# Two pairs of edge groups a turn in TensorE's adjacency loop, block counts rounded up to even

### What is the reference?

```python
deg = jax.ops.segment_sum(jnp.ones_like(dst, dtype=h.dtype), dst, num_segments=n)
norm = jnp.clip(deg, 1.0, None) ** (-0.5)
...
agg = jax.ops.segment_sum(x[src], dst, num_segments=h.shape[0])
```

### Which lines change?

The end of each block's span is computed from a visit count rounded up to an even number (`halves_c` is the count plus one, halved; `count_c` twice that). A block with an odd count gets one more visit, of the pair after its last one or of padding; its edges that don't fall into the block give no one in the one-hot tiles. The last span still ends at a multiple of 8. TensorE's loop runs over half the numbers and handles two slots a turn; GpSimd's and VectorE's loops keep their form.

```diff
-    VISITS = NB * EP + RING
+    VISITS = NB * (EP + 1) + RING
...
-                end = pe.value_load(spans[0:1, n, 0:1], min_val=n + 1, max_val=VISITS)
+                end = pe.value_load(spans[0:1, n, 0:1], min_val=2 * n + 2, max_val=VISITS) // 2
...
-                with pe.Fori(begin, end) as v:
-                    pe.wait_ge(hot_ready, v + RING + 1)
-                    for h in range(2):
-                        slot = hot[:, bass.ds(v % RING, 1), h, :].rearrange("p s d -> p (s d)")
-                        mm = nc.tensor.matmul(bank("adj", n)[:, 0:KEY], slot[:, KEY:HOT], slot[:, 0:KEY],
-                                              start=False, stop=False, skip_group_check=True)
-                    mm.then_inc(hot_used, 1)
+                with pe.Fori(begin, end) as half:
+                    for two in range(2):
+                        pe.wait_ge(hot_ready, half * 2 + (RING + 1 + two))
+                        for h in range(2):
+                            slot = hot[:, bass.ds(half % (RING // 2) * 2 + two, 1), h, :].rearrange("p s d -> p (s d)")
+                            mm = nc.tensor.matmul(bank("adj", n)[:, 0:KEY], slot[:, KEY:HOT], slot[:, 0:KEY],
+                                                  start=False, stop=False, skip_group_check=True)
+                        mm.then_inc(hot_used, 1)
...
-            nc.vector.tensor_scalar(count_c, count_c, 1.0, None, ALU.max).then_inc(counts_ready, 1)
+            link(nc.vector.tensor_scalar(count_c, count_c, 1.0, None, ALU.max))
+
+            link(nc.vector.tensor_tensor(ends_c[:, 0:1], ends_c[:, 0:1], count_c, ALU.subtract))
+            link(nc.vector.tensor_scalar(halves_c, count_c, 1.0, None, ALU.add))
+            link(nc.vector.tensor_scalar(halves_c, halves_c, 1, None, ALU.arith_shift_right))
+            link(nc.vector.tensor_scalar(count_c, halves_c, 2.0, None, ALU.mult))
+            nc.vector.tensor_tensor(ends_c[:, 0:1], ends_c[:, 0:1], count_c, ALU.add).then_inc(counts_ready, 1)
```

More of the change, by code:

```diff
@@ L138, in gnn_lstm_kernel @@
         count_c = staging(1, NB)
+        halves_c = staging(1, NB).bitcast(I32)
         ends_f = staging(NB, 1)
@@ L500, in _ @@
             for n in range(NB):
-                end = pool.value_load(spans[0:1, n, 0:1], min_val=n + 1, max_val=VISITS)
+                end = pool.value_load(spans[0:1, n, 0:1], min_val=2 * n + 2, max_val=VISITS)
                 back = pool.value_load(spans[0:1, n, 1:2], min_val=-VISITS, max_val=EP)
@@ L1074, in _ @@
             dve.wait_ge(spans_ready, 3)
-            last_round = dve.value_load(rounds[0:1, 0:1], min_val=NB // RING + 1, max_val=VISITS // RING)
+            last_round = dve.value_load(rounds[0:1, 0:1], min_val=2 * NB // RING + 1, max_val=VISITS // RING)
             one_hot(0, 1)
```

### What did one profiled run look like?

The page is one execution under the profiler, slowest core; times in us unless marked ns, Lnnn a source line. Parts: engine busy times, 40 slices in busy tenths (PEclk is TensorE's granted clock), DMA queues, the critical chain, the costliest instruction groups (busy, mean ns, idle before and its releaser), DMA issues.

```text
span 1115.4 us, 14872 instructions
## 1 busy us (share of the span) xinstructions
PE 963.0 (86%) x4971; PEld 554.6 (50%) x4971; DVE 637.3 (57%) x1084; ACT 446.8 (40%) x872; POOL 308.3 (28%) x478
## 2 busy tenths in 40 slices
PE   3699878799999999999982999999998889987761
PEld 1244323355544444444471655677775557765440
DVE  4876876600021332222227999944449996678993
ACT  4635413100031000122238667732236664457781
POOL 2322102200021000000007555532225555455550
PEclk8799778899999999999995999999999999999996
DMA  5200010000004000011117000000000000000002
GB/s 157 92 1 1 1 38 10 2 1 1 1 0 152 1 1 1 29 38 38 38 75 303 1 1 1 1 1 1 1 1 1 1 1 1 1 1 1 1 1 93
DMA packets 10348, 30.34 MB, mean 27 GB/s; under 512 B 556, under 2 KB 744, under 8 KB 10025
## 3 DMA queue, kind: packets, MB, share of 16 engines
q1 hardware_dynamic: 10281, 29.42, 7.4%
HBM read 16.62 MB, written 12.80 MB: 26 GB/s over the span
## 4 chain that ended last, share of the span: by engine, by line
PE 60%; DVE 15%; issue 7%; POOL 7%; ACT 6%; DMA 2%; SPq 1%; POOLq 0%; DVEq 0%; ACTq 0%
PE ps L772 18%; PE ps L752 12%; DVE arena L1194 6%; PE ps L683 6%; PE ps L702 6%; PE ps L574 5%; DVE arena L1207 4%; PE ps L625 4%; POOL arena L524 3%; ACT arena L949 3%; PE ps L589 3%; PE ps L707 3%; PE ps L690 3%; DMA arena<-in_x 2%; POOL arena L541 2%
## 5 line engine op out<-in xcount | busy, mean ns | idle before, releaser
L772 PE MATMUL ps<-arena 128*128 128x312 bf16 (+1 forms) x3072 | 429.9, 298 | 69.3 <-DVE arena L1194 42.4
L772 PEld LDWEIGHTS ps<-arena 128*128 128x128 bf16 x3072 | 290.4, 97 | 208.8 <-DVE arena L1194 74.2
L524 POOL TENSOR_TENSOR arena<-arena 128x313 f32<-128x313 f32 (+1 forms) x160 | 121.5, 760 | 488.8 <-ACT arena L950 488.8
L1194 DVE TENSOR_TENSOR arena<-arena,ps 128x1252 f32<-128x1252 f32 (+1 forms) x144 | 206.6, 1435 | 86.5 <-PE ps L772 86.5
L949 ACT ACTIVATE arena<-arena 128x939 f32<-128x939 f32 (+1 forms) x160 | 157.5, 984 | 189.9 <-DVE arena L1194 189.8
L1207 DVE TENSOR_TENSOR_SCAN arena<-arena 128x313 f32<-128x313 f32 (+1 forms) x160 | 157.0, 981 | 11.6 <-POOL arena L524 11.5
L752 PE MATMUL ps<-arena 128*128 128x512 f32 (+1 forms) x384 | 134.6, 512 | 0.0
L752 PEld LDWEIGHTS ps<-arena 128*128 128x128 f32 x384 | 72.3, 189 | 61.3 <-issue 61.1
L625 PE MATMUL ps<-arena 125*128 x208 | 67.1, 442 | 27.2 <-DVE arena L1070 21.4
L1069 DVE TENSOR_SCALAR arena<-arena 125x500 bf16<-125x500 int16 x208 | 71.8, 345 | 25.2 <-PE ps L625 22.4
L960 ACT ACTIVATE arena<-arena 128x313 f32<-128x313 f32 (+1 forms) x160 | 73.2, 457 | 19.3 <-DVE arena L1207 18.6
(11 more groups left out here) (149 smaller groups left out, 791.2 us busy)
## 6 DMA issues: line engine op xcount, KB each, us to landing
zx_kept<-arena SPq DMA_DIRECT2D x1, 10000.0 KB, 27.4
arena<-in_L_gnn_w SPq DMA_DIRECT2D x4, 1024.0 KB, 13.0
arena<-in_x SPq DMA_DIRECT2D x5, 500.0 KB
out<-arena SPq DMA_DIRECT2D x10, 250.0 KB
arena<-in_L_gnn_fc_w SPq DMA_DIRECT2D x1, 1024.0 KB, 20.8
arena<-in_L_ffn_W_f SPq DMA_DIRECT2D x1, 1024.0 KB, 5.4
arena<-in_L_ffn_W_i SPq DMA_DIRECT2D x1, 1024.0 KB, 7.8
arena<-in_L_ffn_W_o SPq DMA_DIRECT2D x1, 1024.0 KB, 11.2
```

Source lines behind the costliest of these rows:

```text
L524: nc.gpsimd.tensor_tensor(g[:, 1, :], g[:, 1, :], g[:, 3, :], ALU.mult).then_inc(ig_ready, 1)
L772: mm = nc.tensor.matmul(ps[:, 4 * (n % 2) + q, 0:w], w_part[part][:, k, q, j * P:(j + 1) * P], oper[sw.source][:, k, a:a + w], start=(part ...
L1194: nc.vector.tensor_tensor(z if sw.keep else g, z, ps[:, half:half + 4, 0:w], ALU.add)\
```

### What were the times without the change?

| what | value |
|---|---|
| time, median of 3 runs | 1116.12 us (1115.88 to 1117.11) |
| time of the profiled execution | 1117.16 us |
| its span in the profile | 1115.4 us |
| TensorE matmul busy | 963.0 us, 86% |
| VectorE busy | 637.3 us, 57% |
| adjacency matmuls (L625) | 208, 67.1 us busy, 27.2 us idle before them |
| one-hot comparisons of 500 columns (L1069) | 208, 71.8 us busy, 25.2 us idle before them |
| last adjacency matmul | ends near 149 us |

### Faster or slower?

Change in run time: +0.26%.

The changed kernel takes 1119.01 us (median of 20 runs, 1117.49 to 1122.03), the kernel before 1116.28 us (20 runs, 1114.62 to 1119.84): the ratio is 1.0026, 95% interval [1.0018, 1.0033]. It is slower by 2.7 us. The profiled execution has a span of 1117.0 us, after 1115.4 us before, 1.6 us more.

What follows compares the result with a forecast made beforehand. It took VectorE to bound the early blocks and TensorE the later ones, at half clock near the end. 0.5 + 2.1 + 8 = 10.6 us more gave 1126.5 us, 8 times in 10 between 1117 and 1131 us.

Steps and rivals of the forecast that it cites:

- 16 visits more, 120 in all, 240 matmuls: Whole loop: 104 visits plus odd-count and padding visits give 116 or 118, rounded to 120, 16 visits more.
- Early, in blocks 0 to 3, VectorE sets the pace and nothing much moves, +0.5 us: Early blocks: VectorE paces at 0.84 us a visit; two more visits cost 1.7 us, shorter PE loop gives some back: +0.5 us.
- In blocks 4 to 14, where TensorE computes a projection between one block and the next, +2.1 us: Between projections TensorE never stops; fewer turns save nothing, and five added visits at 0.43 us cost 2.1 us.
- From block 15 on: At half clock TensorE limits; 0.96 us per added visit, 9 or 10 us, less about 1.5 us saved at full clock: +8 us.
- The clock falls again: From block 15: TensorE's clock falls to half near 125 us and stays there, making each added visit cost 0.96 us.
- The strongest way to the other side: From block 15: denser two-pair turns keep the clock full, ten blocks take 25 us instead of 30, 1113.5 us; faster: chance 0.1.
- The small operations on VectorE cost nothing: Before the loop: new small VectorE operations on counts end while x is still landing and cost nothing.

Runs made afterwards that it cites:

- All three kernels with one visit a turn and one-column opening and closing matmuls: The kernel before (1116.28 us); the changed kernel with one visit a turn (1131.17 us); the same with counts rounded down, 88 visits (1102.58 us).

### Why was the prediction wrong, though its direction was right?

The forecast was 1126.5 us, 10.4 us slower (its terms add up to 10.6); measured were 1119.01 us, 2.7 us slower. The words used here: the destinations are cut into 25 blocks, 0 to 24; a visit is two matmuls for one pair of edge groups that reaches a block; a turn is one pass of TensorE's loop over the visits of a block.

The main cause of the measured outcome is that two effects of nearly the same size stand against each other. Sixteen empty visits cost 15.3 us: with the counts rounded up to even and TensorE's loop left at one visit a turn the kernel took 1131.17 us, where the kernel before took 1115.83 us beside it. Handling two visits a turn gives 12.6 us of it back (the changed kernel is 2.7 us above the kernel before, this one 15.3 us), and 2.7 us of slowdown are left.

Point by point:

- *16 visits more, 120 in all, 240 matmuls.* Right in the total. It was put together wrongly: two to four of them were called padding behind the last block. The two traces show all of blocks 0 to 3 odd before (17, 7, 7 and 5 visits became 18, 8, 8 and 6), so four of the sixteen are early, five in blocks 4 to 14 and seven in blocks 15 to 24, and the change adds no padding.
- *Early, in blocks 0 to 3, VectorE sets the pace and nothing much moves, +0.5 us.* From the landing of x, the node features, to block 4 the time fell by 0.9 us in spite of four visits more. TensorE's turn of 0.92 us was slower than VectorE's 0.84 us a visit and mattered there too: with one visit a turn the four visits cost 3.5 us, and two a turn took 4.5 us back. From 33 to 60 us VectorE was as good as always busy in both kernels (26.65 of 27.00 us before), but before the change it got ahead of TensorE there and then stood still: from 60 to 67 us it was busy for 4.40 us of 7.00, and for all 7.00 after the change.
- *In blocks 4 to 14, where TensorE computes a projection between one block and the next, +2.1 us.* Right: 49.2 us became 51.3. TensorE was busy without a gap (51.00 of 51.00 us from 67 to 118 us in both kernels), the projections' matmuls keep a backlog, most turns are hidden, and an empty visit costs its 0.43 us of array time. Not all turns are: with even counts and one visit a turn these blocks took 53.0 us, so two a turn is worth 1.7 us here.
- *From block 15 on, where nothing stands between blocks: the clock is half, the array is the limit, each visit costs 0.96 us and only 1.5 us are saved at full clock, +8 us in all.* This is the step that failed. Measured were +0.3 us (31.5 to 31.8). The prediction read 2.89 us of matmuls within 3.45 us at half clock as an array at its limit. But the blocks came as far apart at full clock: with the opening and closing matmuls of a block made 500 columns wide, so that the clock stayed at 1.00, a block of three took 3.40 us after 3.43, and the kernel 1116.53 us, the same as before (ratio 1.0002 [0.9991, 1.0013]). What paced these blocks at both clocks was the loop's turn. At half clock the matmuls only stretched into the gap that the turn left. The price of a visit was nearly right for another reason than the one given: seven visits with one a turn cost 6.5 us, 0.93 each, and that is a turn. What was mis-sized is the saving, put at 1.5 us. Two visits take one turn of 1.51 us instead of two of 0.92, so a block of two has one turn less and a block of four two; that takes 6.2 us back (38.0 to 31.8).
- *The clock falls again.* It stayed full. All three kernels with one visit a turn and one-column opening and closing matmuls fell to 0.50 in this stage; the changed kernel didn't. Two visits a turn by itself is not what holds it: with the counts rounded down (88 visits, two a turn) it went down to 0.83 and 0.66 over stretches of 5 us. How much of the gain needs the full clock stays open. When gaps were put into the changed kernel, the clock dipped, and one block of four took 3.50 us from its opening to its closing instead of 3.05 to 3.08; but where the distance to the next block could be read, it was still 3.75 us.
- *The strongest way to the other side: full clock, blocks of 2.5 us, 1113.5 us.* Its condition came true and its price did not. Four visits in two turns take 3.75 us, because each turn still has 0.7 us of gap and each block adds another 0.7 us to its two turns of 1.51 us.
- *The small operations on VectorE cost nothing.* Right: the first comparison after the statistics starts at 33.73 us before and 33.80 us after.

The Trainium skill, Advanced Engine Details and Errata, section Clock Domains, says that "the PE sequencer runs at 1.2 GHz while the PE array runs at up to 2.4 GHz", and that the array's clock gate does not hold the sequencer back. The traces agree as to the gate: a turn of one visit takes 0.91 to 0.93 us with the array's clock at 1.00 (the kernel before with wide opening and closing matmuls, near 129 us) and 0.92 to 0.96 us at 0.50 (the kernel before, near 144 us). In this case a pair of single turns (1.84 us) became one double turn of 1.51 us, so 0.33 us went with one branch, the counter and the start of a new turn. The same page of the Trainium skill, section Control Flow Timing, gives about 108 ns for a compare-and-branch; by that figure, as an estimate, the branch is a third of it, and no run here measures it alone.

### What carries over to other kernels?

When an engine's rows show "issue" gaps once a loop turn, measure the turn by the distance of its starts, in a stretch at each clock, before calling the array the limit: a busy share of 84% at half clock (2.89 of 3.45 us) was here only work stretched into gaps that the turn leaves. Unrolling a loop pays for the turns that are not hidden (12.6 us for 60 turns here), and little where a backlog hides them. Rounding counts up for it has its own price, 15.3 us for 16 visits here. On this kernel the empty visits cost more than the unrolling gave. With fewer odd counts it would pay: at 0.96 us an empty visit and 12.6 us of gain the two would meet at about 13 of them, an estimate from these two runs that was not tested.

### What did the runs show of the hardware?

- A turn of TensorE's loop with a wait and two matmuls whose addresses come from registers takes 0.92 us against 0.43 us of array time at full clock; with two such visits (four matmuls) in it, 1.51 us. Behind a projection the same instructions ran at 0.43 us a visit (eight matmuls in 1.71 us).
- TensorE's clock went to half (0.50) in the same stage of three kernels with one visit a turn, and stayed at 1.00 when two matmuls a block were made 500 columns wide. The time of the kernel didn't change: 1116.53 us, 1115.83 us for the kernel before beside it, ratio 1.0002 [0.9991, 1.0013].
- In the kernel with gaps the clock was granted at 0.66, 0.80, 0.86 and again 1.00 in successive 5 us, with no work moved in to bring it back; in the kernel before it stayed at 0.50 until the dense matmuls that follow the stage.
